# Three instead of two natural tiles by halves, two blocks exchanged between engines, and later counts and rows in a two-stage adapter kernel

**Profile.** The page is one execution under the profiler, slowest core; times in us unless marked ns, Lnnn a source line. Parts: engine busy times, 40 slices in busy tenths (PEclk is TensorE's granted clock), DMA queues, the critical chain, the costliest instruction groups (busy, mean ns, idle before and its releaser), DMA issues.

```text
span 74.8 us, 2150 instructions
## 1 busy us (share of the span) xinstructions
PE 69.2 (93%) x359; PEld 56.4 (75%) x359; DVE 39.9 (53%) x121; ACT 46.4 (62%) x124; POOL 27.4 (37%) x68
## 2 busy tenths in 40 slices
PE   5999999899989999999999999999999999999800
PEld 2229989799968888888888888888888888888500
DVE  3248859699888599915943213396495311300000
ACT  2954799968885995649851552993993263336320
POOL 6547878789405999991007300000000000000000
PEclk9999999999999999999999999999999999999996
DMA  0899999999999403446996444443344435333423
GB/s 0 190 291 401 391 397 355 365 372 412 405 399 405 195 11 96 109 114 146 248 380 208 116 109 111 111 101 96 86 105 105 109 91 125 89 90 111 140 61 88
DMA packets 7921, 14.46 MB, mean 193 GB/s; under 512 B 1664, under 2 KB 2240, under 8 KB 7904
## 3 DMA queue, kind: packets, MB, share of 16 engines
q1 hardware_dynamic: 7280, 12.78, 53.7%
q0 software_dynamic: 288, 1.05, 5.0%
q10 hardware_dynamic: 336, 0.46, 1.9%
HBM read 9.56 MB, written 4.72 MB: 191 GB/s over the span
## 4 chain that ended last, share of the span: by engine, by line
PE 79%; DVE 7%; DMA 3%; issue 3%; DVEq 2%; ACT 1%; ACTq 0%
PE z_ps L802 37%; PE u_ps L802 29%; PE u_ps L755 11%; DMA head_sb<-head 3%; DVE blocks L223 2%; DVEq L189 1%; ACT z_tile L467 1%; DVE u_raw L240 1%; PE rows_ps L755 1%; PE slots_ps L755 1%; DVEq L223 0%; DVE in_slot L612 0%; ACT u_hi L522 0%; DVE onehot L589 0%; DVE pos_row L581 0%
## 5 line engine op out<-in xcount | busy, mean ns | idle before, releaser
L645 DVE TENSOR_TENSOR u_lo<-u_raw,u_hi 128x512 fp32r<-128x512 f32 x17 | 12.2, 722 | 17.2 <-ACT u_hi L480 17.0
L360 POOL TENSOR_TENSOR w_raw<-w_raw,eye_sb 128x128 f32<-128x128 f32 x20 | 13.8, 718 | 9.7 <-DMA w_raw<-w 5.8
L802 PE MATMUL z_ps<-w_hi,u_hi 128*128 (+1 forms) x40 | 15.5, 392 | 0.3 <-ACT u_hi L522 0.3
L802 PE MATMUL z_ps<-w_lo,u_hi 128*128 (+1 forms) x40 | 15.4, 389 | 0.0
L755 PE MATMUL u_ps<-blocks,x_all 128*128 128x128 f32 x120 | 14.6, 278 | 0.3 <-issue 0.3
L755 PEld LDWEIGHTS u_ps<-blocks,x_all 128*128 128x128 f32 x120 | 13.8, 192 | 1.3 <-DMA x_all<-x 0.9
L480 ACT CAST u_hi<-u_raw 128x512 fp32r x19 | 11.8, 621 | 4.8 <-issue 4.7
L802 PE MATMUL u_ps<-w_lo,u_hi 128*128 x32 | 12.5, 389 | 0.0
L802 PE MATMUL u_ps<-w_hi,u_hi 128*128 x32 | 12.5, 389 | 0.0
L443 ACT COPY u_raw<-u_ps 128x128 f32 x48 | 9.3, 280 | 4.0 <-PE u_ps L755 3.4
L630 DVE TENSOR_TENSOR w_lo<-w_raw,w_hi x16 | 10.8, 737 | 1.5 <-ACT w_hi L458 1.5
(11 more groups left out here) (78 smaller groups left out, 47.2 us busy)
## 6 DMA issues: line engine op xcount, KB each, us to landing
out<-z_tile SPq DMA_DIRECT2D x66, 64.0 KB, 1.6
x_all<-x SPq DMA_DIRECT2D x14, 256.0 KB, 4.6
w_raw<-w SPq DMA_DIRECT2D x6, 512.0 KB, 6.8
w_raw<-w SPq DMA_DIRECT2D x4, 256.0 KB, 5.5
w_raw<-w POOLq DMA_DIRECT2D x2, 512.0 KB, 5.6
x_all<-x SPq DMA_DIRECT2D x4, 128.0 KB, 5.9
out<-z_tile ACTq DMA_DIRECT2D x6, 64.0 KB, 2.0
tab_sb<-tab ACTq DMA_DIRECT2D x1, 68.0 KB, 2.0
```

What stands on the lines that cost most here:

```text
L360: nc.gpsimd.tensor_tensor(at, at, ident, ALU.add).then_inc(eye_added, 1)
L645: v.tensor_tensor(by_chunk(u_lo[:, t % U_RING, :]), u_raw[:, :, bass.ds(start, P)], by_chunk(u_hi[:, t % U_RING, :].bitcast(F32)), ALU.sub ...
L802: return nc.tensor.matmul(z_bank(t)[:], u_part[:, u, c * P:(c + 1) * P], chunk_of(w_part, k, c), start=first, stop=last)
```

**Old kernel.**

| what | us |
|---|---|
| median of the runs | 76.96 |
| the profiled execution: its time | 77.13 |
| the profiled execution: its span | 74.8 |
| TensorE busy | 69.2 (93%) |
| ScalarE, VectorE, GpSimd busy | 46.4, 39.9, 27.4 |
| share of TensorE in the chain that ended last | 79% |
| TensorE idle ahead of the first sorted product (21.51 us) | 0.32 |
| one VectorE move of half a tile out of PSUM | 0.62 |
| mean granted TensorE clock | 0.992 of full |

**Computes.**

```python
# x [64, 32, 512], ids0 in 3..7, ids1 in 0..15, w0 [8, 512, 512], w1 [16, 32, 32]
x = x + einsum('bsi,boi->bso', x, w0[ids0])      # an adapter for each batch
x = x + einsum('bct,bcd->bdt', x, w1[ids1])      # mixes the 32 channels of a batch
```

**Modification.** The last three natural tiles (TRIO: 13, 14, 15) go by halves. Tile 13 is still loaded whole. The first halves go to the PSUM banks z_ps[1], slots_ps, rows_ps, the second halves to u_ps banks. ScalarE moves the first halves of 13 and 14 and the second of 14, VectorE the first of 15 and the seconds of 13 and 15. Block 9 is built by GpSimd and block 14 by VectorE; VectorE builds one block more (3, 5, 7) before the counts chain. `counts` stands behind tile 3 instead of 1, `rows` behind tile 6 instead of 4. Chunk 2 of the first weight's lo goes from VectorE to GpSimd. In each sorted tile but the first the four u_hi x w_hi products come first, and the wait for w_lo stands behind them. Declarations that only follow from this are left out.

```diff
-PAIR = (NAT - 2, NAT - 1)
+TRIO = (NAT - 3, NAT - 2, NAT - 1)
-BY_POOL = (0, 1, 2, 4, 6, 8, 10, 12, 14, 15)
+BY_POOL = (0, 1, 2, 4, 6, 8, 9, 10, 12, 15)
-EYE_AFTER, COUNTS_AFTER, ROWS_AFTER = 3, 1, 4
+EYE_AFTER, COUNTS_AFTER, ROWS_AFTER = 3, 3, 6
-HI_AFTER = {9: 3}
-LO_BY_POOL, LO_BY_DVE = (0,), (1, 2, 3)
+HI_AFTER = {9: 2}
+LO_BY_POOL, LO_BY_DVE = (0, 2), (1, 3)
...
-            return ((slots_ps, rows_ps), (u_ps[PAIR[0] % U_BANKS], u_ps[PAIR[1] % U_BANKS]))[h][i]
+            return ((z_ps[1], slots_ps, rows_ps), [u_ps[n % U_BANKS] for n in TRIO])[h][i]
...
 # GpSimd
             lo_first(0)
+            lo_first(2)
             eye_first(3)
 # ScalarE
-                if n == TO_ACT[-1]:
-                    at = places(ENG.Activation, PAIR[0])
                 out_of_psum(n)
...
+                if n == TO_ACT[-2]:
+                    at = fours(ENG.Activation, pos_row, SLOTS * TRIO[0], ROWS - CH, 2 * SLOTS)
+                    hi_first(2)
-            act.wait_ge(pair_ready, 1)
-            moved_half(nc.scalar.copy, 0, 0, at).then_inc(act_half_moved, 1)
+            for i in range(2):
+                act.wait_ge(trio_ready, i + 1)
+                moved_half(nc.scalar.copy, i, 0, at[SLOTS * i:SLOTS * (i + 1)]).then_inc(act_half_moved, 1)
...
-            act.wait_ge(pair_ready, 3)
-            moved_half(nc.scalar.copy, 0, 1, at).then_inc(act_half_moved, 1)
+            act.wait_ge(trio_ready, 5)
+            moved_half(nc.scalar.copy, 1, 1, at[SLOTS:]).then_inc(act_half_moved, 1)
 # VectorE
-            for n in BY_DVE[BY_BOTH:BY_BOTH + 2]:
+            for n in BY_DVE[BY_BOTH:BY_BOTH + 3]:
                 block(n)
...
-            block(BY_DVE[BY_BOTH + 2])
+            block(BY_DVE[BY_BOTH + 3])
...
-            for n in BY_DVE[BY_BOTH + 3:]:
+            for n in BY_DVE[BY_BOTH + 4:]:
                 block(n)
...
             lo_first(1)
-            lo_first(2)
-            at = places(ENG.DVE, PAIR[1])
+            at_last, at_first = places(ENG.DVE, TRIO[2]), places(ENG.DVE, TRIO[0])
...
-            dve.wait_ge(pair_ready, 2)
-            moved_half(v.tensor_copy, 1, 0, at).then_inc(dve_half_moved, 1)
-            dve.wait_ge(pair_ready, 4)
-            moved_half(v.tensor_copy, 1, 1, at).then_inc(dve_half_moved, 1)
+            dve.wait_ge(trio_ready, 3)
+            moved_half(v.tensor_copy, 2, 0, at_last).then_inc(dve_half_moved, 1)
+            dve.wait_ge(trio_ready, 4)
+            moved_half(v.tensor_copy, 0, 1, at_first).then_inc(dve_half_moved, 1)
+            dve.wait_ge(trio_ready, 6)
+            moved_half(v.tensor_copy, 2, 1, at_last).then_inc(dve_half_moved, 1)
 # TensorE
-                pe.wait_ge(meta_ready, 1)
-                for i, n in enumerate(PAIR):
-                    pe.wait_ge(x_half_landed[0][i], 16)
+                pe.wait_ge(meta_ready, 1)
+                for i, n in enumerate(TRIO):
+                    if i == 0:
+                        pe.wait_ge(x_landed[n], 16)
+                    else:
+                        pe.wait_ge(x_half_landed[0][i - 1], 16)
...
                 if t > 0:
-                    pe.wait_ge(w_split, (k + 1) * CHUNKS - len(LO_BY_DVE))
-                    pe.wait_ge(first_lo, len(LO_BY_DVE))
-                if t > 0:
+                    pe.wait_ge(w_hi_ready, (k + 1) * CHUNKS)
                     pe.wait_ge(u_hi_ready, t)
...
                 for c in range(CHUNKS):
                     add(u_hi, w_hi, c, first=(c == 0))
+                pe.wait_ge(w_split, (k + 1) * CHUNKS - len(LO_BY_DVE))
+                pe.wait_ge(first_lo, len(LO_BY_DVE))
+                for c in range(CHUNKS):
                     add(u_hi, w_lo, c)
```

More of the change, by code:

```diff
@@ L32 @@
 WARM_UP, AFTER_POS = 7, 2
-PAIR = (NAT - 2, NAT - 1)
+TRIO = (NAT - 3, NAT - 2, NAT - 1)
 TO_DVE = (10, 11)
-TO_ACT = tuple(n for n in range(PAIR[0]) if n not in TO_DVE)
+TO_ACT = tuple(n for n in range(TRIO[0]) if n not in TO_DVE)
 BY_BOTH = 2
-BY_POOL = (0, 1, 2, 4, 6, 8, 10, 12, 14, 15)
+BY_POOL = (0, 1, 2, 4, 6, 8, 9, 10, 12, 15)
 BY_DVE = tuple(range(BY_BOTH)) + tuple(n for n in range(NAT) if n not in BY_POOL)
-EYE_AFTER, COUNTS_AFTER, ROWS_AFTER = 3, 1, 4
+EYE_AFTER, COUNTS_AFTER, ROWS_AFTER = 3, 3, 6
 FIRST_AFTER = 13
-HI_AFTER = {9: 3}
-LO_BY_POOL, LO_BY_DVE = (0,), (1, 2, 3)
+HI_AFTER = {9: 2}
+LO_BY_POOL, LO_BY_DVE = (0, 2), (1, 3)
 H_ALL = 0
@@ L141, in build @@
         tab_copied = sem("tab_copied")
-        x_landed = [sem(f"x_landed{n}") for n in range(PAIR[0])]
-        x_half_landed = [[sem(f"x_half_landed{h}_{i}") for i in range(2)] for h in range(2)]
+        x_landed = [sem(f"x_landed{n}") for n in range(TRIO[1])]
+        x_half_landed = [[sem(f"x_half_landed{h}_{n}") for n in TRIO[1:]] for h in range(2)]
         chunk_landed = [sem(f"chunk_landed{c}") for c in range(CHUNKS)]
@@ L148, in build @@
         dve_block = sem("dve_block")
-        pair_ready = sem("pair_ready")
+        trio_ready = sem("trio_ready")
         act_half_moved = sem("act_half_moved")
@@ L227, in halves, with trio_bank @@
             return slice(h * CHUNKS // 2, (h + 1) * CHUNKS // 2)
-        def pair_bank(i, h):
-            return ((slots_ps, rows_ps), (u_ps[PAIR[0] % U_BANKS], u_ps[PAIR[1] % U_BANKS]))[h][i]
+        def trio_bank(i, h):
+            return ((z_ps[1], slots_ps, rows_ps), [u_ps[n % U_BANKS] for n in TRIO])[h][i]
         def places(which, n):
@@ L240, in moved_half @@
                 last = copy(u_raw[:, halves(h), bass.ds(at[j], CH)],
-                            by_chunk(pair_bank(i, h)[:])[:, halves(h), j * CH:(j + 1) * CH])
+                            by_chunk(trio_bank(i, h)[:])[:, halves(h), j * CH:(j + 1) * CH])
             return last
@@ L289, in _ @@
             load_chunk(1)
-            for n in range(FIRST_AFTER, PAIR[0]):
+            for n in range(FIRST_AFTER, TRIO[1]):
                 load_x(n)
@@ L293, in _ @@
             for h in range(2):
-                for i, n in enumerate(PAIR):
+                for i, n in enumerate(TRIO[1:]):
                     sp.dma_start(x_all[:, n, columns(h)], x[n * P:(n + 1) * P, columns(h)]
@@ L518, in _ @@
             act.wait_ge(act_moved, len(TO_ACT))
-            act.wait_ge(act_half_moved, 1)
+            act.wait_ge(act_half_moved, 2)
             act.wait_ge(dve_half_moved, 1)
@@ L527, in _ @@
             (_, new), (start, following) = numbers(ENG.Activation, 0, 2)
-            act.wait_ge(act_half_moved, 2)
-            act.wait_ge(dve_half_moved, 2)
+            act.wait_ge(act_half_moved, 3)
+            act.wait_ge(dve_half_moved, 3)
             u_high(1, start)
@@ L696, in _ @@
             dve.wait_ge(dve_moved, len(TO_DVE))
-            dve.wait_ge(act_half_moved, 1)
+            dve.wait_ge(act_half_moved, 2)
             dve.wait_ge(dve_half_moved, 1)
@@ L700, in _ @@
             low_half(0).then_inc(u_lo_half, 1)
-            dve.wait_ge(act_half_moved, 2)
-            dve.wait_ge(dve_half_moved, 2)
+            dve.wait_ge(act_half_moved, 3)
+            dve.wait_ge(dve_half_moved, 3)
             v.tensor_copy(high[:, halves(1)], raw[:, halves(1)]).then_inc(u_hi_rest, 1)
@@ L757, in mixed, with mix_trio @@
                 return last
-            def mix_pair():
+            def mix_trio():
                 pe.wait_ge(meta_ready, 1)
-                for i, n in enumerate(PAIR):
-                    pe.wait_ge(x_half_landed[0][i], 16)
+                for i, n in enumerate(TRIO):
[3 more added lines that the diff above has]
+                        pe.wait_ge(x_half_landed[0][i - 1], 16)
                     if n in BY_DVE:
@@ L767, in mix_pair @@
                         pe.wait_ge(pool_block, BY_POOL.index(n) + 1)
-                    mixed(n, range(CHUNKS // 2), pair_bank(i, 0)).then_inc(pair_ready, 1)
-                for i, n in enumerate(PAIR):
+                    mixed(n, range(CHUNKS // 2), trio_bank(i, 0)).then_inc(trio_ready, 1)
+                for i, n in enumerate(TRIO):
                     held = n - U_BANKS
-                    pe.wait_ge(x_half_landed[1][i], 16)
+                    if i > 0:
+                        pe.wait_ge(x_half_landed[1][i - 1], 16)
                     pe.wait_ge(act_moved if held in TO_ACT else dve_moved, moved_before(held))
-                    mixed(n, range(CHUNKS // 2, CHUNKS), pair_bank(i, 1)).then_inc(pair_ready, 1)
+                    mixed(n, range(CHUNKS // 2, CHUNKS), trio_bank(i, 1)).then_inc(trio_ready, 1)
             def counts():
@@ L853, in _ @@
             warm(AFTER_POS)
-            for n in range(PAIR[0]):
+            for n in range(TRIO[0]):
                 mix(n)
@@ L859, in _ @@
                     rows()
-            mix_pair()
+            mix_trio()
             second = place_of(1)
```

**After the run.** Change in run time: -1.0%.

| | before | changed |
|---|---|---|
| median, us | 77.03 (4 runs) | 76.38 (4 runs) |
| lowest to highest, us | 76.88 to 77.09 | 75.94 to 77.22 |
| profiled execution: time, span | 77.13, 74.8 | 76.50, 74.3 |
| TensorE, VectorE, GpSimd busy | 69.2, 39.9, 27.4 | 68.5, 39.7, 28.5 |
| first mix starts | 5.30 | 4.99 |

The ratio is 0.990, 95% interval 0.985 to 0.995: 1.0% less, and anything from 0.5 to 1.5% fits the runs. The changed kernel's four runs lie 1.28 us apart, against 0.21 us before; the run of 77.22 us was in a slower state, and the ratios, and the medians and run counts given for the experiments, leave such runs out (without it the changed kernel's median is 76.27 us).

What follows compares the result with a forecast made beforehand. TensorE, hardly resting from 5.3 us on, sets the end, so only cuts in its stalls count: 0.42 + 0.12 = 0.54 us, of which 0.48 kept, giving 76.48 us; range 76.25 to 76.78.

Steps and rivals of the forecast that it cites:

- The stall ahead of the tenth tile: TensorE's mixes: tenth tile starts 0.42 us late because VectorE makes block 9 behind the table; GpSimd making it saves 0.42.
- the wait of rows: Before the rows product TensorE waits 0.12 us for VectorE's counts chain; placed behind the seventh tile, 0.12 us saved.
- The third tile by halves: Boundary to first product: 0.32 us idle mostly closes, but buys nothing, since u's low half waits for VectorE's last move.
- The order of the products: Sorted tiles: the order of high and low products adds and removes none; every later pair is already dense.
- ScalarE's two moves in a row: ScalarE now moves two half tiles in a row, so 0.48 us is kept of the 0.54 sum.

**Why the prediction was right, and where it was not.**

The forecast was 76.48 us, from a sum of 0.54 us of which 0.48 was kept; 76.38 was measured against 77.03, 0.65 less. What it said of TensorE's stalls held; which part of the change removes the larger of them, and what happens on ScalarE at the end, it did not have.

**The main cause** of the shorter time is that TensorE's stalls in the mixes went: some 0.6 of the 0.97 us by which its last product ends earlier. From counts to the second sorted tile it took 17.16 us before. With the small products two tiles later it takes 14.73 us, but the two tiles now ahead of counts, 16 instructions of 0.1135 us, account for 1.82 us of the 2.43; the other 0.61 us are gained. All five kernels with later counts and rows took 14.73 to 14.76 us here. With the later counts and rows and VectorE's earlier fourth block alone, the rest as before, it was 14.75 us; with the rest of the change but neither these nor the block exchange it was 17.17.

**The stall ahead of the tenth tile, 0.42 us, and the wait of rows, 0.12 us:** both sizes right. The mixes behind rows ran in one piece, and from the mix behind counts to rows it took 0.13 us less.

**Which part of the change removes the first of them** is the step that missed. The prediction gave its 0.42 us to block 9 going to GpSimd. With the exchange alone the stall did go, but only 0.27 us came through, as VectorE reached the first half tile 0.46 us after its mix, before 0.14, and TensorE's idle time ahead of the first product grew from 0.32 to 0.64 us. With the exchange left out, counts and rows later and VectorE making one block more ahead of the table, block 9 was that block: the stall went and VectorE was free in time. From counts on 0.59 us came through, 0.13 of them from rows; from the first mix on it was 0.49, as TensorE's mixes ahead of counts took 0.10 us more. So the exchange isn't needed for the stall in that kernel; the whole change without the exchange was not run. The prediction did not work out VectorE's new order block by block.

**The third tile by halves buys nothing:** right for the stretch that it is meant for. With it, the new order of products and the moved low chunk alone, the kernel took 77.01 us against 76.97, and the stretch from the first mix to the second sorted tile stayed at 19.15 us. TensorE began its products with no gap and then waited for the low half of u, which hangs on VectorE's move of the very last half tile in both kernels.

**The order of the products adds and removes none:** right. The changed kernel with the old order had a ratio of 0.991 against 0.990, and the same 46.40 us from the second sorted tile to the last product's end.

**ScalarE's two moves in a row,** for which 0.06 us were held back, cost nothing: TensorE went straight on. ScalarE did cost time elsewhere, which the prediction did not have. In the last tiles it issues stores, casts and copies in one chain, with hardly any slack; when one store issue took 887 ns instead of at most 383, the last copy came 0.52 us behind the last product. That gave back half of the profiled execution's gain.

**Two things beside the sum** helped the measured number. In the profiled execution the first mix began 0.31 us earlier, as a load landed sooner; that is chance. And the part of the time that lies outside the profile's span is 2.13 us on average in the changed kernel and 2.35 in the kernel before. All four kernels with three tiles by halves had 2.13 to 2.19, the other four 2.35 to 2.40. So about 0.2 of the 0.65 us between the medians is not in the span at all. What in these kernels shortens it was not tested; that the third tile by halves did not lower the time (its median span was 74.8 us, the kernel before's 74.6 in the same session) fits a gain outside and a late last copy inside. That the total came so close to the sum is in part luck: the profiled execution is 0.63 us shorter because it gained 0.65 us from the first mix to the second sorted tile, 0.31 by the earlier load and some 0.15 outside the span, and lost 0.49 by the late last copy.

**Open:** whether the slow store issue belongs to the kernels with three tiles by halves. On ScalarE it stood in the profiled execution of all three with the old order of ScalarE's last steps (887, 1095, 1848 ns) and in none of the other five (at most 383 ns), one execution each; no run repeats it. But SyncE's store issues, 314 ns as a rule, were slow in single cases in all eight executions, up to 710 ns in the kernel before and up to 1439 ns in the changed one, so slow issues as such are not new.

Open too is how much of the 1.0% the stalls bring by themselves. Two kernels with later counts and rows but only two tiles by halves were as quick as the changed kernel from counts to the second sorted tile, yet their times had ratios of 0.996 (0.992 to 1.000) and 0.998 (0.994 to 1.001). Some 0.2 us of the difference from 0.990 lies outside the span; the rest may be the scatter of the runs, and no run settles it.

**What to carry to other kernels.**

Where an engine makes small operands in a fixed order, ask which one stands behind the long chain. Moving one of them ahead of the chain removed the wait here as well as giving one to another engine did, and left the maker free sooner. A gap closed at a boundary is a gain only if the wait behind it also moves; follow the next semaphore before adding the gap to the sum. When a stall upstream goes, look at the engine that was hidden behind it, here VectorE in front of the half tiles and ScalarE behind the last product.

**What the runs showed of the hardware.**

The issue of one DMA by ScalarE, 322 to 383 ns as a rule, took 887, 1095 and 1848 ns in single cases while SyncE was issuing stores too, and everything behind it on ScalarE slipped by as much as it was late. In the first two of these executions an issue of SyncE that overlapped it took 943 and 1147 ns; in the third SyncE's took 0.32 us each.

VectorE's subtraction for one low chunk (128x512, both inputs in SBUF) took 1.29 us at 17.60, while GpSimd was at its own two (17.07 to 20.02), and 0.69 us at 22.07 in the same execution, begun while GpSimd was idle. The Trainium skill says, on the page "SBUF — State Buffer", section "Who interferes with whom", that a VectorE instruction with two SBUF inputs contends with a GpSimd instruction that reads SBUF. This trace agrees, with 0.60 us on one instruction. What it costs depends on when the two meet. Between 17 and 21 us of the eight profiled executions VectorE began such a chunk ten times while GpSimd had 0.2 us or more to go in an instruction with two inputs in SBUF. All ten times it ended 0.54 or 0.55 us behind the end of that instruction, so that the chunk took 0.78 us where it began late in GpSimd's and 1.45 us where it began early. The second of GpSimd's two chunks took 1.71 to 1.73 us, the first 1.27 or 1.28. In the changed kernel VectorE met GpSimd's first chunk, which GpSimd had before too; it met it because it came to its own chunk 0.95 us sooner (17.60 against 18.55). In the kernel with the exchange alone both of VectorE's chunks took 0.94 us for this reason, which is part of why it was late for the half tiles.

TensorE's pace near the start differs from one execution to the next. Its products of 512 columns started 0.43 us apart from 0.92 us on, the pace of the lower clock level, 1.2 GHz. In the changed kernel two of them were 0.23 us apart from 4.13 on, which is the upper level, 2.4 GHz. In two of the other kernels the mixes still started 0.21 us apart until 6.25 and 6.4 us, and only then 0.11; that cost them 0.6 us. TensorE had been at its warm-up products from 0.92 us on in all of them, and the profile's granted clock reads 1.00 there, so what held the pace down is not shown.
